# Merges of the wide rows in a graph network stack: who copies the smaller halves back, and where the merges stand

**Profile.** The page is one execution under the profiler, slowest core; times in us unless marked ns, Lnnn a source line. Parts: engine busy times, 40 slices in busy tenths (PEclk is TensorE's granted clock), DMA queues, the critical chain, the costliest instruction groups (busy, mean ns, idle before and its releaser), DMA issues.

```text
span 1962.5 us, 26182 instructions
## 1 busy us (share of the span) xinstructions
PE 1483.8 (76%) x8997; PEld 850.8 (43%) x8997; DVE 1497.1 (76%) x2539; ACT 804.7 (41%) x2292; POOL 1290.0 (66%) x1196
## 2 busy tenths in 40 slices
PE   3879588887878779797978789887978878792404
PEld 1545344444444545444444445445444544451202
DVE  1345887878797887879798888879798787969653
ACT  5454435353452535344353545354353535321101
POOL 2037776768767676767767676767767675776720
PEclk9888778777887888777788987786887878776655
DMA  4123433333342333333343333423243342112220
GB/s 134 54 55 80 66 78 59 88 59 66 47 84 60 67 78 59 88 24 90 57 67 78 64 84 60 88 24 90 57 67 78 58 89 24 28 26 29 26 17 5
DMA packets 106625, 120.25 MB, mean 61 GB/s; under 512 B 71486, under 2 KB 71614, under 8 KB 106430
## 3 DMA queue, kind: packets, MB, share of 16 engines
q0 software_dynamic: 36864, 37.82, 19.5%
q1 hardware_dynamic: 69566, 79.98, 13.0%
HBM read 109.27 MB, written 8.45 MB: 60 GB/s over the span
## 4 chain that ended last, share of the span: by engine, by line
DVE 49%; PE 26%; issue 10%; POOL 9%; ACT 3%; DMA 1%; DVEq 1%; POOLq 0%; SPq 0%; ACTq 0%
POOL slots L416 8%; PE ps_tr L657 8%; DVE slots L1071 7%; DVE slots L1070 6%; DVE lists L1267 5%; PE ps_tr L665 3%; PE ps_tr L646 3%; PE ps_misc L765 2%; PE ps_misc L836 2%; PE ps_prod L676 2%; DVE y_mid L1062 2%; DVE low L1063 2%; DVE slots L1110 2%; DVE merged L1071 1%; DVE stat_norm L1046 1%
## 5 line engine op out<-in xcount | busy, mean ns | idle before, releaser
L416 POOL DMA_INDIRECT slots<-h_rows,row_no x1152 | 1278.1, 1110 | 589.1 <-issue 345.5
L475 ACT ACTIVATE columns_t<-ps_tr 128x512 f32<-128x512 f32 (+1 forms) x160 | 93.5, 591 | 656.8 <-PE ps_tr L665 434.5
L657 PE MATMUL ps_tr<-adj_t,y_mid 128*128 128x512 bf16 x1024 | 302.4, 442 | 34.2 <-DVEq L1064 31.8
L1070 DVE TENSOR_TENSOR slots<-slots 128x512 f32<-128x512 f32 (+3 forms) x160 | 174.7, 1092 | 47.1 <-DMA slots<-h_rows,row_no 31.6
L657 PEld LDWEIGHTS ps_tr<-adj_t,y_mid 128*128 128x128 bf16 x1024 | 107.0, 112 | 202.3 <-issue 136.9
L1267 DVE MAX8 lists<-ps_key 128x8 f16<-128x1024 f32 x128 | 157.8, 1233 | 48.2 <-PE ps_key L746 32.5
L494 ACT ACTIVATE h<-x,stat_norm 128x64 f32<-128x64 f32 x384 | 128.0, 335 | 113.9 <-DVEq L1048 113.9
L1071 DVE TENSOR_TENSOR slots<-slots 128x512 f32<-128x512 f32 (+3 forms) x160 | 173.5, 1084 | 0.0
L630 PE MATMUL ps_tr<-ident_h,adj_n 128*128 128x128 f16 x1024 | 101.7, 263 | 80.0 <-ACT adj_t L475 39.9
L646 PE MATMUL ps_tr<-h_t,w_l_sb 65*128 65x512 f32 x192 | 155.7, 919 | 0.5 <-ACT h_t L475 0.5
L665 PE MATMUL ps_tr<-adj_t,low 128*64 128x512 bf16 x1024 | 149.4, 418 | 0.0
(11 more groups left out here) (210 smaller groups left out, 2578.9 us busy)
## 6 DMA issues: line engine op xcount, KB each, us to landing
adj_f<-in_adj SPq DMA_DIRECT2D x128, 512.0 KB, 4.6
slots<-h_rows,row_no POOLq DMA_INDIRECT x1152, 3.1
x<-in_x SPq DMA_DIRECT2D x16, 256.0 KB, 3.1
h_rows<-h SPq DMA_DIRECT2D x16, 256.0 KB, 2.9
out<-x SPq DMA_DIRECT2D x16, 256.0 KB, 2.6
xc<-in_L_gnn_W SPq DMA_DIRECT2D x1, 64.0 KB
w_sb<-in_L_gnn_W SPq DMA_DIRECT2D x2, 32.0 KB
h_rows<-zeros SPq DMA_DIRECT2D x2, 32.0 KB, 1.5
```

What stands on the lines that cost most here:

```text
L416: pool.indirect_dma_start(out=slots[:, slot_of(par, s), t * C:(t + 1) * C], out_offset=None, in_=table[par][:, :], in_offset=bass.Indirect ...
L475: act.activation(dst, view, ACT.Copy, scale=scale).then_inc(tr_free, 1)
L657: nc.tensor.matmul(dst[:, :], top_halves(pair_of)[:, j, :], adj_t[g % 3][:, columns[j]], start=(j == 0 and not begun), stop=False)
L1070: st.done(v.tensor_tensor(low_to, first, second, ALU.min))
```

**Timings so far.**

| what | value |
|---|---|
| time, median of 3 runs | 1961.05 us (1960.03 to 1966.52) |
| the profiled execution's own time | 1964.29 us |
| its span | 1962.5 us |
| mean granted TensorE clock | 0.783 |
| TensorE (PE) busy | 1483.8 us, 76% |
| VectorE (DVE) busy | 1497.1 us, 76% |
| ScalarE (ACT) busy | 804.7 us, 41% |
| GpSimd (POOL) busy | 1290.0 us, 66% |
| chain that ended last | DVE 49%, PE 26%, issue 10%, POOL 9%, ACT 3% |

**Task.**

```python
# layers 0, 1, 2, 3; each: h = relu(layernorm(x)), x = x + layer(h, adj)
h = jnp.maximum(_layernorm(x, axis=-1), 0.0)
x = x + _L1_gnn_ref(h, adj, L1_gnn_W, L1_gnn_b)
...
# layer 1
for _ in range(DEPTH):                      # DEPTH = 3
    h = jnp.einsum('bij,bjd->bid', g, h)
    outs.append(h)
...
# layer 2
vals = jnp.where(valid[..., None], x[:, None, :, :], big)
sv = jnp.sort(vals, axis=2)
...
for tau, wt in zip(TAUS, QWEIGHTS):
    ...
    q = gather(lo) * (1.0 - frac) + gather(hi) * frac
    agg = agg + wt * q
```

**Change tried.** The copy of the minima from the spare area to the lower half is now made by ScalarE, with a semaphore each way (`lower_sorted`, `lower_copied`). The three in-place stages stand elsewhere in VectorE's order: stage 0 directly behind `merge_first`, ahead of lin1's scaling and split; stages 1 and 2 behind `weigh_odd` and `weigh_even`, ahead of v1's scaling and split. Before, stage 0 stood behind `weigh_last` and stages 1 and 2 behind v1's split. ScalarE makes the first two copies behind its second cast of a turn and the third behind the first half of v1. The views move to a common helper; sizes and values stay.

```diff
--- before.py
+++ after.py
@@ -234,6 +234,7 @@
         gathered = [[sem(f"gathered{i}_{k}") for k in range(2)] for i in range(2)]
         slots_read = sem("slots_read")
         wide_summed = sem("wide_summed")
+        lower_sorted, lower_copied = sem("lower_sorted"), sem("lower_copied")
         result_ready = sem("result_ready")
         out_done = sem("out_done")
         v_step, pool_step, slow_step = sem("v_step"), sem("pool_step"), sem("slow_step")
@@ -276,6 +277,25 @@
                 first, upper = 2 * SLOTS - first, 1 - upper
             eight = slots[:, first:first + SLOTS, cols].rearrange("p (g s) w -> p g s w", g=2)
             return eight[:, :, 2 * upper:2 * upper + 2, :]
+
+        A_COLS, B_COLS = [slice(t * C, (t + 1) * C) for t in (WIDE_A, WIDE_B)]
+
+        def in_merged(par, first, n, step=1):
+            if par:
+                first = LIST - 1 - first - (n - 1) * step
+            return merged[:, first:first + (n - 1) * step + 1:step, :]
+
+        def merge_halves(g, stage):
+            par = g % 2
+            if stage == 0:
+                return in_merged(par, 4, 4), in_merged(par, 8, 4), merge_low[:, 0:4, :]
+            if stage == 1:
+                fours = merged[:, 2:14, :].rearrange("p (g s) c -> p g s c", s=4)
+                halves = [fours[:, :, 0:2, :], fours[:, :, 2:4, :]]
+                return halves[par], halves[1 - par], merge_low[:, 0:6, :].rearrange("p (g s) c -> p g s c", s=2)
+            twos = merged[:, 1:15, :].rearrange("p (g s) c -> p g s c", s=2)
+            halves = [twos[:, :, 0, :], twos[:, :, 1, :]]
+            return halves[par], halves[1 - par], merge_low[:, 0:7, :]
 
         def slot_of(par, s):
             return 3 * SLOTS - 1 - s if par else s
@@ -523,6 +543,11 @@
                     act.wait_ge(slots_read, g - 1)
                 act.activation(slots[:, slot_of(g % 2, 0), 0:F], h2[g % 2][:, :], ACT.Copy).then_inc(h2_in_slot, 1)
 
+            def lower_copy(g, stage):
+                lower, _, spare = merge_halves(g, stage)
+                act.wait_ge(lower_sorted, 3 * g + stage + 1)
+                act.activation(lower, spare, ACT.Copy).then_inc(lower_copied, 1)
+
             def hidden(g, i):
                 act.wait_ge(misc_full, MISC[f"hid.{i}", g] + 1)
                 act.activation(hid_t[:, i * HALF:(i + 1) * HALF], ps_misc[:, :], ACT.Relu,
@@ -560,8 +585,13 @@
                 if b is not None:
                     halves("h1", b, h1_t[:, :])
                 casts(1, 2)
+                if c is not None:
+                    lower_copy(c, 0)
+                    lower_copy(c, 1)
                 if b is not None:
                     half_of("v1", b, 0, columns_t[:, :])
+                if c is not None:
+                    lower_copy(c, 2)
                 casts(2, 3)
                 if b is not None:
                     half_of("v1", b, 1, columns_t[:, :])
@@ -1109,35 +1139,18 @@
                 st.done(v.tensor_tensor(wires(par, 2, 3, 1, cols), first, second, ALU.min))
                 st.done(v.tensor_tensor(wires(par, 10, 3, 1, cols), first, second, ALU.max))
 
-            A_COLS, B_COLS = [slice(t * C, (t + 1) * C) for t in (WIDE_A, WIDE_B)]
-
-            def in_merged(par, first, n, step=1):
-                if par:
-                    first = LIST - 1 - first - (n - 1) * step
-                return merged[:, first:first + (n - 1) * step + 1:step, :]
-
             def merge_first(g):
                 par = g % 2
                 for first, n, s, wire, gap in ((2, 3, 1, 1, 2), (10, 3, 1, 2, 2), (8, 2, 7, 0, 7)):
                     compare(in_merged(par, wire, n, gap), in_merged(par, SLOTS + wire, n, gap),
                             wires(par, first, n, s, A_COLS), wires(par, first, n, s, B_COLS))
 
-            def merge_in_place(lower, upper, spare):
-                compare(spare, upper, lower, upper)
-                step(v.tensor_copy(lower, spare))
-
-            def merge_middle(g):
-                par = g % 2
-                merge_in_place(in_merged(par, 4, 4), in_merged(par, 8, 4), merge_low[:, 0:4, :])
-
-            def merge_rest(g):
-                par = g % 2
-                fours = merged[:, 2:14, :].rearrange("p (g s) c -> p g s c", s=4)
-                halves = [fours[:, :, 0:2, :], fours[:, :, 2:4, :]]
-                merge_in_place(halves[par], halves[1 - par], merge_low[:, 0:6, :].rearrange("p (g s) c -> p g s c", s=2))
-                twos = merged[:, 1:15, :].rearrange("p (g s) c -> p g s c", s=2)
-                halves = [twos[:, :, 0, :], twos[:, :, 1, :]]
-                merge_in_place(halves[par], halves[1 - par], merge_low[:, 0:7, :])
+            def merge(g, stage):
+                lower, upper, spare = merge_halves(g, stage)
+                at_least(dve, lower_copied, 3 * g + stage)
+                st.done(v.tensor_tensor(spare, lower, upper, ALU.min))
+                step(v.tensor_tensor(upper, lower, upper, ALU.max))
+                dve.sem_inc(lower_sorted, 1)
 
             def wide_sum(g):
                 par = g % 2
@@ -1145,6 +1158,7 @@
                 first = 0 if par else LIST - used
                 top = merged[:, first:first + used, :]
                 w = weight[g % 2][:, T:COLS, :].rearrange("p a r -> p (a r)")[:, first:first + used]
+                dve.wait_ge(lower_copied, 3 * g + 3)
                 step(v.tensor_tensor(top, top, w.unsqueeze(2).to_broadcast([P, used, C]), ALU.mult))
                 step(v.tensor_reduce(agg_w[:, :], top.rearrange("p r c -> p c r"), AX.X, ALU.add))
                 step(v.tensor_copy(parts_w[:, 0, :], agg_w[:, :]))
@@ -1388,20 +1402,21 @@
                     widest(listed[:, :], key_w[:, :], key_left)
                 if c is not None:
                     merge_first(c)
+                    merge(c, 0)
                 if b is not None:
                     propagate(b, "lin1")
                 if c is not None:
                     weigh_odd(c)
+                    merge(c, 1)
                     weigh_even(c)
+                    merge(c, 2)
                 if b is not None:
                     wide_drops(b)
                 if c is not None:
                     weigh_last(c)
-                    merge_middle(c)
                 if b is not None:
                     propagate(b, "v1")
                 if c is not None:
-                    merge_rest(c)
                     wide_sum(c)
                     narrow_sum(c)
                     aggregate(c)
```

**Forecast.** VectorE was taken to set the end in steady turns, with TensorE's stretches between. Saving 2.8 us in 14 turns and 1.5 us in two gave 42 us (1919 us); 14 us from the clock gave 1905 us, range 1862 to 1930.

**After the run.** Faster: a run takes 5.8% less time than it did.

The kernel after takes 1849.78 us (1848.78 to 1851.47, 4 runs) beside 1963.78 us for the kernel before in the same comparison: ratio 0.942, 95% interval 0.9385 to 0.9447.

What follows compares the result with a forecast made beforehand.

Steps and rivals of the forecast that it cites:

- The merges leave the chain: VectorE between v1's split and weighted sum: two stages, 3.56 us, go; stage 0 costs 0.8 us; net 2.8 us a turn.
- The window ahead of v1's scaling: VectorE before v1's scaling: gains 2.4 us of minima and maxima, loses stage 0 (1.1 us), has 1.96 us room; fits.
- ScalarE has room for the copies: ScalarE ahead of v1's scaling: idle for 11.77 us there, so the copies it takes over hide.
- a bonus of 1 us a turn: TensorE before layer 2's small network: earlier sums may keep 2.4 GHz; 1 us a turn, 14 us in all.
- the case in which the 4 us vanish: VectorE's wait for layer 2's small network, about 4 us a turn, goes entirely; the range's low end, 1862 us.
- The order of sizes: Whole kernel: the moved merges were to give 42 us, TensorE's clock only 14 us.
- The way to slower: TensorE, held back 0.8 us before v1, stays at 1.2 GHz: turns gain 2.8, lose 5.7 us; about 2000 us.

**Why the prediction was right in direction and wrong in size.**

The kernel went from 1963.78 to 1849.78 us, 114 us less; 1905 us were forecast, with a range from 1862 to 1930 us. The main cause is TensorE's clock. The program goes through about the same turn once for each graph. Before the change TensorE ran out of work twice a turn, for 1.8 us before it spreads the sum of the wide rows (nodes with many neighbours) and for 2.2 us before it transposes agg, layer 2's aggregate. In nine of ten turns it fell to 1.2 GHz behind that, and VectorE then waited for it. With the sums earlier the gaps are gone or under 0.6 us, and TensorE stays at 2.4 GHz in that part of all eleven turns between 330 and 1560 us. In the kernel before, with those two gaps filled by matmuls that compute nothing needed, the time was 1879.03 us beside 1959.89 us: 81 us are won by the clock with VectorE's order untouched. The rest of the gain is VectorE's own shorter way to the weighted sum, 2.9 us a turn. One turn of the kernel before, in which the clock happened not to fall, took 106.2 us where the median is 112.1 us.

**The merges leave the chain: right.** The forecast was that two stages, 3.56 us between v1's split and the weighted sum, go, that stage 0 ahead of lin1's split gives 0.8 us back, and that 2.8 us a turn remain. Measured: v1's scaling is 0.7 us later in the turn, the weighted sum 2.9 us earlier. The window ahead of v1's scaling held the moved work: VectorE's wait there, 19.1 us from 400 to 1600 us before, is 1.3 us in the same stretch after.

**ScalarE has room for the copies: right, but they matter little.** They took 0.42 to 0.58 us in its idle time. With the new places and VectorE's own copies the kernel took 1856.58 us, ratio 0.946 (0.94 to 0.9513), so nearly all of the gain is the order. With ScalarE's copies at the old places it took 1965.33 us, ratio 1.003 (0.9989 to 1.0063): 24 us less work on VectorE, worth nothing, because it waited 1.35 us a turn for the copies and its long waits for TensorE stayed.

**The clock was counted as a bonus of 1 us a turn: this step failed, in size.** The forecast saw the wait for the small network's product (about 4 us a turn) and the clock of 0.50, and put down 14 us for all turns. The clock gave 5.7 us a turn after the weighted sum: 3.3 us up to the small network's product and 2.5 us from there to the wide rows' lists. The second part was left out altogether, although VectorE's wait for the row keys there, 22.8 us over the same stretch, stood in the list of waits; it was the same slow TensorE. So the low end of 1862 us, meant as the case in which the 4 us vanish, was no bound. The two parts, 2.9 and 5.7 us, are the 8.7 us by which the median turn is shorter (112.1 to 103.4 us, unrounded). Over the 15 turns from the first turn's start to the last one's it is 121 us (1657 to 1536 us), as not every turn gains as much; from the last turn's start to the end of the run the kernel after is 6.5 us slower, and the profiled executions differ by 115.5 us in all.

**The order of sizes was upside down.** A delay of 2.06 us a turn ahead of the weighted sum, put into the kernel after, took it from 1849.78 to 1963.07 us: 113 us for 33 us of work (the kernel before took 1963.78 us beside the first time and 1959.89 us beside the second). TensorE's gap of 2.2 us before agg came back, and with it the fall of its clock (0.771 as a mean, 0.828 without the delay). What a microsecond costs VectorE there depends on whether TensorE's clock falls.

**The way to slower did not come.** It was feared that TensorE would stay at 1.2 GHz through v1, since its wait for lin1's split grows. That wait did grow (2.58 us in one turn of the trace after, 1.10 us in one of the trace before), but TensorE did not stay slow for v1: v1's scaling is only 0.7 us later in the turn.

The Trainium skill, "TensorE: Matmul & The Clock Gate", section "HAM oscillation — how this bites in real kernels", describes kernels in which waits between groups of matmuls take the clock down again and again, so that the cost of the change is paid in every turn. The traces agree in that the fall comes again in nine of ten turns of the kernel before, at 0.50 where the same stretch is at 1.00 after. Gaps of 1.8 and 2.2 us went ahead of it here, and in one turn the same gaps did not bring it. Its cure there is to bring the work closer together; filling the gaps with useless matmuls is what this case measured, 81 us.

What stays open is how the clock's share divides between the two gaps. With the sum delayed in the kernel after, the gap before agg came back alone (2.16 us, the other 0.34 us in one turn) and the clock fell, so that one can be enough; no run fills only one of them. It is open too why the clock held in one turn of the kernel before that had both gaps.

**What to carry to other kernels.**

When an engine waits for TensorE in a stretch where the granted clock is 0.50, price the whole stretch at 2.4 GHz and add up every wait behind it; do not put it down as a small bonus. Look upstream for the idle gaps just before the clock falls: closing them can be worth more than the work that is moved to do it, here 5.7 us beside 2.9 us a turn. A cheap test is to fill the gaps with matmuls into a PSUM bank that is overwritten next. Another is to look for a turn in which the clock happened to hold, here 106.2 us beside 112.1 us.

**What the runs showed of the hardware.**

- Useless matmuls made a kernel faster: 16 of 128x128 by 128x512 a turn, 3.8 us of TensorE's time, cut the turn from 112.1 to 105.8 us.
- The cost of a delay is a step. With VectorE making the copies itself in the new places, v1's scaling and the weighted sum both come 1.3 us later than in the kernel after, and the turn is 0.8 us longer. With the sum alone 2 us later it is 9.0 us longer (112.4 beside 103.4). Only the second opens TensorE's gap before agg (2.16 us, 0.2 us in most turns of the first) and lets the clock fall.
- The same two gaps, 1.81 and 2.16 us, once left the clock at 2.4 GHz, in one of ten turns of the kernel before.
- The kernel after is close to another limit. GpSimd's busy time (945.24 us) and its time of issue (252.7 us) add up to nearly the whole of the stretch from 400 to 1600 us, and its wait for the store of the features that it gathers, 105.2 us before, is gone. The row of before, and two of after in the same stretch:

```profile
POOL slots L416 <- DMA h_rows<-h: 105.2, 11, 10.9
...
POOL slots L436 <- issue: 252.7, 827, 0.7
POOL slots L436 <- DMA slots<-h_rows,row_no: 1.2, 4, 0.3
```

  A turn has 72 gathers, at 1.12 us and 0.31 us of issue each 103 us, and takes 103.4 us. No run tried a shorter turn.
